# One PSUM bank more for ScalarE, single banks for VectorE: a transformer block's attention scores

## The chip, the cores and the metric

The kernel runs on one core of one Trainium2 chip. Times are device microseconds of one execution, as the median of several runs; "faster" and "slower" are told against the kernel before. The profile and the trace are of one execution of it.

## What is computed

One layer of a transformer on x of shape (8, 512, 128): layer norm, attention with 16 heads of width 8, residual sum, a second layer norm, and a mixture of 8 experts with the top 2 chosen per token and a capacity of 512 rows per expert. All data is float32. Cut to what matters here:

```python
x_h = x.reshape(b, t, h, d).transpose(0, 2, 1, 3)            # h = 16, d = 8
xw  = jnp.einsum('bhtd,hde->bhte', x_h, w_att_val)
att = jnp.einsum('bhte,bhse->bhts', xw, x_h) / jnp.sqrt(d)   # 512 x 512 per head
att = jax.nn.softmax(att, axis=-1)
vx  = (x @ wv_w.T + wv_b).reshape(b, t, h, d).transpose(0, 2, 1, 3)
o   = jnp.einsum('bhts,bhsd->bhtd', att, vx)
x   = x + o.transpose(0, 2, 1, 3).reshape(b, t, e) @ out_w.T + out_b
...
logits = jax.nn.relu(x @ rw1 + rb1) @ rw2 + rb2              # router, top 2 of 8
```

## The kernel before

**Groups and slots.** A batch b has four groups of four heads (g = 0 to 3); G = 4b + g numbers them from 0 to 31. Each group is worked through in 8 slots (j = 0 to 7), in an order written out by hand: all engines run the same double loop over G and j, and a function of G and j says what each of them does there. A softmax needs the maximum of each row of scores, and a row here lies across a partition, so the scores are made twice. First come the plain scores, queries by keys: `plain(X, u, i)` on TensorE (L404 to L416) makes 128 queries by 512 keys for head i of a pair; VectorE takes the negated maximum of the two heads of pair u (`maximum`, L827 to L833). GpSimd writes the maxima beside the queries (`maxima`, L1020 to L1028), and SyncE's queue transposes the result by DMA (L316 to L319). Then `score(G, j, i)` (L394 to L402) makes the scores with the maximum already taken off, keys on the partitions, and ScalarE takes the exponential (`exps`, L576 to L582). `values(G, st)` (L418 to L427) multiplies the probabilities by the values, four heads side by side, into one bank of its own (`acc`). The plain scores run about ten slots ahead of the scores.

**A slot on TensorE** (L488 to L505): score, plain score, score, plain score; then in every second slot the value products of the group; then the small products that a table (`SMALL`, L52 to L60) puts there: projections, transposes, the router's layers. Each entry of the table says which engine reads the result.

**PSUM.** There are eight banks of 512 floats per partition. Banks 0 to 2 take in turn what ScalarE reads (scores and small products), bank 3 is `acc`, and banks 4 to 7 are two pairs that take in turn what VectorE reads: both heads of a pair of plain scores, or one small product in the first bank of a pair. A function counts these uses in order (`turns`, L94 to L108). TensorE waits before a use until the use of the same bank before it has been read: for ScalarE's banks the one three uses back, for VectorE's the one two uses back. `act_read` and `dve_read` count what has been read, `act_full` and `dve_full` what has been written.

**Around it.** VectorE's other work of a slot stands in `side_work` (L835 to L866): dividing the heads by their sums, the residual sum, the second norm's statistics, and, from batch 2 on, the routing of the batch two before, in steps spread over the slots of g = 3, 0 and 1. GpSimd splits queries and keys into bfloat16 parts, normalises, and scatters the chosen rows to the experts. All loops over G and j run from before the first group, where only plain scores are made, to behind the last. After that come the experts, which use all eight banks by number, and a final sum.

Of the kernel before, what the change touches and what calls it, by code (L numbers as in the profile page):

```python
# [23 lines left out]
ALU = mybir.AluOpType  # L24
# [3 lines left out]
P = 128  # L28
# [16 lines left out]
SLOTS = 8  # L45
UNITS = HG * TT
PAIRS = HG * TT // 2
ACT_BANKS, BANK_ACC, BANK_PAIRS = 3, 3, 4

# [42 lines left out]
def turns():  # L94

    act, dve = {}, {}
    for G in range(FIRST, LAST):
        for j in range(SLOTS):
            if live(G, NG):
                for i in range(2):  # L100
                    act["exp", G, 2 * j + i] = len(act)
            X, u = plain_of(G, j)
            if live(X, NG):
                dve["plain", X, u] = len(dve)
            for name, reader, i, part in small_uses(G, j):
                mine = act if reader == "act" else dve
                mine[name, i, part] = len(mine)
    return act, dve  # L108
# [19 lines left out]
def build(nc, x, w_att, wv_w, wv_b, out_w, out_b, rw1, rb1, rw2, rb2, ew1, eb1, ew2, eb2, out):  # L128
# [7 lines left out]
    with ExitStack() as ctx:  # L136
# [96 lines left out]
        def act_bank(name, i, part=0):  # L233
            return ps[:, ACT_TURN[name, i, part] % ACT_BANKS, :]

        def dve_banks(name, i, part=0):
            first = BANK_PAIRS + 2 * (DVE_TURN[name, i, part] % 2)
            return ps[:, first:first + 2, :]


        att_in, raw_in, loaded, small_in = sem("att_in"), sem("raw_in"), sem("loaded"), sem("small_in")
# [41 lines left out]
        @block.sync  # L283
        def _(sp):

            sp.dma_start(x_all[:, 0, :, :], x_in[0]).then_inc(x0_in, 16)
            sp.dma_start(w_small[:, :], w_att.rearrange("h d e -> (h d) e")).then_inc(att_in, 16)
            sp.dma_start(w_raw[:, 0, :], wv_w).then_inc(raw_in, 16)
            sp.dma_start(w_raw[:, 1, :], out_w).then_inc(raw_in, 16)
            sp.dma_start(b_raw[0:NE * HC, :], eb1.rearrange("e (c p) -> (e c) p", p=P)).then_inc(bias_in, 16)  # L290
            sp.dma_start(b_raw[NE * HC:NE * HC + HC, :], rb1.rearrange("(c p) -> c p", p=P)).then_inc(bias_in, 16)
            for b in range(1, NB):
                sp.dma_start(x_all[:, b, :, :], x_in[b]).then_inc(x_rest_in, 16)

            def weights_2(e, r):
                sp.dma_start(w2[r][:, :, :], ew2[e].rearrange("(c p) n -> p c n", p=P)).then_inc(w2_in[r], 16)
                sp.dma_start(b2[r][:, :, :], eb2[bass.ds(e, 1), :].rearrange("(a b) c -> a b c", a=1)
                             .broadcast_to([P, 1, C])).then_inc(w2_in[r], 16)

            def stacked(dst):  # L300
                return dst[:, :, :].rearrange("p a (t c) -> p (a t) c", c=P)

            def flat(src):
                return src[:, :, :, :, :].rearrange("p a t i c -> p (a t i c)")

            def keys(X):
                sp.wait_ge(split_k_done, X + 1)
                need(sp, act_full, act_turn("exp", X - 4, UNITS - 1))
                sp.dma_start_transpose(stacked(ks[X % 4]), flat(ka[X % 2])).then_inc(kT_in[X % 4], 16)

            def queries(X):
                sp.wait_ge(split_done, X + 1)
                need(sp, dve_full, dve_turn("plain", X - 2, PAIRS - 1))
                sp.dma_start_transpose(stacked(qs[X % 2]), flat(qa[X % 4])).then_inc(qT_in[X % 2], 16)

            def queries_less_maxima(X):  # L316
                sp.wait_ge(m_done, X + 1)
                need(sp, act_full, act_turn("exp", X - 2, UNITS - 1))
                sp.dma_start_transpose(stacked(qm[X % 2]), flat(qa[X % 4])).then_inc(mT_in[X % 2], 16)  # L319

            def blanks(n):

                if n < NE // 2:
                    sp.dma_start(rec_d.rearrange("(p e n) r -> p e n r", p=P, n=TT)[:, 2 * n:2 * n + 2, :, :],
                                 blank[:, :, :, :].broadcast_to([P, 2, TT, REC])).then_inc(rec_blank, 16)
                else:
                    for k in range(2):
                        sp.dma_start(y_v[n - NE // 2][:, k, :, :], blank[:, 0, :, 0:C]).then_inc(y_blank, 16)

            for G in range(FIRST, LAST):  # L330
                if live(G + 3, NG):
                    keys(G + 3)
                    queries(G + 3)
                if live(G + 1, NG):
                    queries_less_maxima(G + 1)
                if G == -3:
                    sp.wait_ge(pool_c, 3)
                    sp.dma_start(rw2_s[:, :, 0:NE], rw2.rearrange("(c p) e -> p c e", p=P)).then_inc(loaded, 16)
                if live(G, NE // 2 + NB):
                    blanks(G)  # L340
                if live(G - NE // 2 - NB, 2):
                    r = G - NE // 2 - NB
                    sp.dma_start(w1[r][:, :], ew1[r]).then_inc(w1_in[r], 16)
                    weights_2(r, r)


            def rows(e, r):
                need(sp, xT_full, e - 1)
                need(sp, meta_done, e - 1)
                sp.dma_start(rec_l[r][:, :, :], rec_v[e]).then_inc(rl_in[r], 16)  # L350

            def expert(e, r):
                rows(e, r)
                need(sp, h_full, HC * (e - 1))
                sp.dma_start(w1[r][:, :], ew1[e]).then_inc(w1_in[r], 16)
                need(sp, y_bias, e - 1)
                weights_2(e, r)

            sp.wait_ge(rec_out, 16 * 2 * TT * NB)
            rows(0, 0)  # L360
            rows(1, 1)
            for e in range(2, NE):
                expert(e, e % 2)

            for r in range(2):
                sp.wait_ge(y_out[r], 16 * TT * NE // 2)
            for c in range(NB):
                sp.dma_start(f_y[c][:, :, :, :], y_v[c]).then_inc(f_in[c], 16)
            sp.wait_ge(done_out, 16 * NB)
# [3 lines left out]
        def _(pe):  # L373
# [30 lines left out]
            def plain(X, u, i):  # L404

                pair, tt = u // TT, u % TT
                if u == 0 and i == 0:
                    pe.wait_ge(*landed(kT_in, X))
                    pe.wait_ge(*landed(qT_in, X))
                if i == 0:  # L410
                    need(pe, dve_read, dve_turn("plain", X, u) - 2)
                head = slice(STACK * i, STACK * i + STACK)
                mm = pe.matmul(dve_banks("plain", X, u)[:, i, :], qs[X % 2][head, pair, tt * P:(tt + 1) * P],  # L413
                               ks[X % 4][head, pair, :], start=True, stop=True)
                if i == 1:
                    mm.then_inc(dve_full, 1)  # L416

            def values(G, st):  # L418

# [14 lines left out]
            def small(name, reader, i, part):  # L434
# [1 line left out]
                    need(pe, act_read, act_turn(name, i, part) - ACT_BANKS)  # L436
                    bank = act_bank(name, i, part)
                else:
                    need(pe, dve_read, dve_turn(name, i, part) - 2)
                    bank = dve_banks(name, i, part)[:, 0, :]  # L440
                if name == "avT":
                    pe.wait_ge(av_out, i + 1)
                    mm = token_transposes(bank, lambda tt: av[:, tt * P:(tt + 1) * P])
# [207 lines left out]
        def _(v):  # L651
# [39 lines left out]

            def read_heads(G):
                b, g = G // GB, G % GB
                t4 = dve_banks("avT", G)[:, 0, :].rearrange("p (t h c) -> p t h c", t=TT, h=HG)
                need(v, dve_read, dve_turn("avT", G - 1))
                v.wait_ge(dve_full, dve_turn("avT", G))
                v.reciprocal(inv_sum[:, :, :, :], t4[:, :, :, D:D + 1]).then_inc(inv_q, 1)  # L697
# [6 lines left out]
            def read_out(b):  # L704
                v.wait_ge(xbo_done, b + 1)
                v.wait_ge(dve_full, dve_turn("out", b))
                v.tensor_tensor(x2_all[:, b, :, :].rearrange("p t c -> p (t c)"), dve_banks("out", b)[:, 0, :],
                                x_bo[:, :, :].rearrange("p t c -> p (t c)"), ALU.add).then_inc(dve_read, 1)

            CHAIN = 24  # L710
# [1 line left out]
            def route(i, h):  # L712
# [33 lines left out]
                if h == 1:  # L746
# [2 lines left out]
                    v.wait_ge(dve_full, dve_turn("logit", i))  # L749
                    need(v, egap_done, i)  # L750
                    v.tensor_tensor(logits[:, :, :],
                                    dve_banks("logit", i)[:, 0, 0:TT * NE].rearrange("p (t e) -> p t e", t=TT),
                                    rb2_row[:, :].rearrange("p (a e) -> p a e", a=1).broadcast_to([P, TT, NE]),
                                    ALU.add).then_inc(dve_read, 1)
                elif h == 2:
# [36 lines left out]
                elif h == 16:  # L792
# [2 lines left out]
                    step(v.tensor_copy(rec[i % 2][:, :, 0, C], den[:, :]))  # L795
                    step(v.tensor_tensor(rec[i % 2][:, :, 1, C], e_gap[:, :], den[:, :], ALU.mult))
                    v.wait_ge(dve_full, dve_turn("rank", i))
                    v.tensor_tensor(pos[:, 0, :], dve_banks("rank", i)[:, 0, 0:NE], taken[:, :], ALU.add)
                    v.tensor_tensor(taken[:, :], dve_banks("rank", i)[:, 0, NE:2 * NE], taken[:, :], ALU.add)\
                     .then_inc(dve_read, 1)  # L800
                elif h == 17:
                    v.wait_ge(dve_read, dve_turn("rank", i))
# [24 lines left out]
            def maximum(X, u):  # L827
                pair, tt = u // TT, u % TT
                if u == 0:
                    need(v, m_done, X - 1)  # L830
                v.wait_ge(dve_full, dve_turn("plain", X, u))
                v.tensor_reduce(neg_max[X % 2][:, pair, tt, :, 0], dve_banks("plain", X, u), AXIS.X,  # L832
                                ALU.max, negate=True).then_inc(dve_read, 1)  # L833

            def side_work(G, j):  # L835

# [86 lines left out]
        def _(pool):  # L923
# [96 lines left out]
            def maxima(X):  # L1020

                m, into = neg_max[X % 2], qa[X % 4]
                pool.wait_ge(*landed(qT_in, X))
                pool.wait_ge(dve_read, dve_turn("plain", X, PAIRS - 1))
                pool.tensor_scalar(into[:, :, :, :, MROW:MROW + 1], m[:, :, :, :, :], 1.0, 0.0, ALU.mult, ALU.add)                    .then_inc(max_q, 1)  # L1025
                pool.wait_ge(max_q, X + 1)
                pool.tensor_tensor(into[:, :, :, :, MROW + 1:MROW + 2], m[:, :, :, :, :],
# [120 lines left out]
```

## Time and profile before

| | |
|---|---|
| time, median of 3 runs | 593.53 us (592.81 to 595.59) |
| the profiled execution's time | 594.22 us |
| its span on the core | 592.5 us |
| granted TensorE clock, mean | 0.929 |
| TensorE / VectorE / ScalarE / GpSimd busy | 84% / 71% / 59% / 52% |

The span is what the profiler shows of the core's work; the execution's time is a little longer. In the profile PE is TensorE's matmuls, PEld its weight loads, DVE VectorE, ACT ScalarE, POOL GpSimd and SP SyncE; a small q behind an engine's name is its sequencer. L413 is line 413 of the kernel. Busy shares are over the whole span; attention runs up to about 460 us, the experts behind it. The chain of waits goes back from the last instruction to whatever released each one; "issue" is time for which the profile shows no reason.

### The profile page before, as it was taken

The page shows a single profiled execution, that of the slowest core. Times are in us where ns is not written, and L with a number is a line of the kernel's source. Part 1 is how long each engine was busy: PE and PEld are TensorE (multiplying, and loading weights), DVE is VectorE, ACT ScalarE, POOL GpSimd, SP SyncE. Part 2 cuts the span into 40 slices and gives each one's busy share as a digit, 9 for nine tenths or more (in the row PEclk, how much of TensorE's full clock was granted, in tenths as well). Part 3 has the DMA queues.
Part 4 walks back from the last instruction along what each step waited for, and adds up shares of the span by engine and source line. Part 5 has one row for each costly group of instructions (what it writes and reads, how often), then busy time and mean ns, then how long its engine had stood idle before and what let it go on. Part 6 is the DMA issues. An engine that isn't in the chain of part 4 may idle for free.

```text
span 592.5 us, 9429 instructions
## 1 busy us (share of the span) xinstructions
PE 499.1 (84%) x3015; PEld 176.4 (30%) x3015; DVE 417.8 (71%) x794; ACT 347.4 (59%) x676; POOL 307.3 (52%) x648
## 2 busy tenths in 40 slices
PE   4389999999999999999999999999997513999800
PEld 2032223222323322332322233222323201777600
DVE  3898888879988996898799889979922230344425
ACT  2047787878787777777787877787785201222100
POOL 5964442753377458528853864683360642255520
PEclk9679999999999999999999999999999565999965
DMA  6356645464446526342342364143210001244138
GB/s 192 55 96 136 108 108 108 81 134 90 89 108 117 121 58 104 77 55 45 73 72 39 56 91 69 24 91 56 19 23 1 2 3 56 82 136 140 36 135 312
DMA packets 127784, 50.36 MB, mean 85 GB/s; under 512 B 105833, under 2 KB 119873, under 8 KB 127736
## 3 DMA queue, kind: packets, MB, share of 16 engines
q1 hardware_dynamic: 122936, 44.82, 36.4%
q0 software_dynamic: 3072, 2.52, 1.6%
q10 hardware_dynamic: 1728, 2.43, 1.2%
q8 instruction: 24, 0.39, 0.3%
q14 instruction: 24, 0.20, 0.1%
HBM read 13.64 MB, written 14.78 MB: 48 GB/s over the span
## 4 chain that ended last, share of the span: by engine, by line
PE 69%; DVE 13%; DMA 5%; issue 4%; ACT 4%; POOL 2%; SPq 2%; POOLq 0%; DVEq 0%; ACTq 0%
PE ps L425 18%; PE ps L401 14%; PE ps L413 10%; DVE neg_max L832 7%; PE ps L469 5%; PE ps L530 5%; PE ps L520 5%; PE ps L431 4%; ACT probs L581 3%; PE ps L459 3%; DMA probs<-expert_rows 2%; PE ps L464 2%; PE ps L478 1%; PE ps L473 1%; DMA x_all<-in_L_attn_x_dram 1%
## 5 line engine op out<-in xcount | busy, mean ns | idle before, releaser
L832 DVE TENSOR_REDUCE neg_max<-ps 128x2 f32<-128x1024 f32 x256 | 308.3, 1219 | 36.3 <-PE ps L413 34.7
L581 ACT ACTIVATE probs<-ps 128x512 f32<-128x512 f32 x512 | 273.4, 605 | 79.5 <-PE ps L401 79.4
L401 PE MATMUL ps<-qm,ks 64*128 64x512 bf16 x512 | 136.9, 386 | 7.9 <-ACT probs L581 5.5
L413 PE MATMUL ps<-ks,qs 64*128 64x512 bf16 x512 | 133.9, 386 | 10.1 <-DVE neg_max L832 9.8
L425 PE MATMUL ps<-probs,va 128*9 128x512 f32 x1024 | 133.9, 595 | 0.1
L1071 POOL DMA_INDIRECT dispatched_rows<-rec,slot x64 | 64.0, 1001 | 35.5 <-issue 28.1
L401 PEld LDWEIGHTS ps<-qm,ks 64*128 64x128 bf16 x512 | 35.8, 93 | 150.6 <-ACT probs L581 115.1
L1025 POOL TENSOR_SCALAR qa<-neg_max 128x16 bf16<-128x16 f32 x32 | 8.4, 261 | 101.8 <-DVE neg_max L832 101.8
L1112 POOL DMA_INDIRECT expert_rows<-y,meta x32 | 31.1, 971 | 45.6 <-DVE y L899 38.3
L413 PEld LDWEIGHTS ps<-ks,qs 64*128 64x128 bf16 x512 | 34.1, 95 | 37.7 <-DVE neg_max L832 23.1
L469 PE MATMUL ps<-yT,rw_s 128*128 128x512 f32 x64 | 37.0, 669 | 0.8 <-ACT yT L612 0.8
L520 PE MATMUL ps<-xT,w 128*128 128x512 f32 x64 | 31.6, 636 | 0.8 <-ACT xT L635 0.8
L530 PEld LDWEIGHTS ps<-w,hT 128*128 128x128 f32 x256 | 29.7, 192 | 5.9 <-issue 5.3
L530 PE MATMUL ps<-w,hT 128*128 128x128 f32 x256 | 30.0, 276 | 1.7 <-DVE hT L887 1.7
L425 PEld LDWEIGHTS ps<-probs,va 128*9 128x9 f32 x1024 | 15.2, 89 | 53.5 <-issue 29.6
L895 DVE TENSOR_TENSOR yb<-ps,b 128x512 f32<-128x512 f32 x8 | 5.5, 692 | 35.4 <-PE ps L530 35.4
L1031 POOL TENSOR_SCALAR ln_b<-mv_b 128x4 f32<-128x4 f32 x8 | 1.6, 201 | 51.5 <-DVE mv_b L668 51.5
L635 ACT ACTIVATE xT<-ps 128x512 f32<-128x512 f32 x8 | 4.8, 597 | 39.4 <-PE ps L511 39.4
L612 ACT ACTIVATE hid<-ps,b_hid 128x512 f32<-128x512 f32 x32 | 22.0, 688 | 7.2 <-PE ps L469 6.3
L697 DVE RECIPROCAL inv_sum<-ps 128x16 f32<-128x16 f32 x32 | 8.2, 257 | 24.7 <-PE ps L431 23.7
L625 ACT ACTIVATE av<-ps 128x512 f32<-128x512 f32 x32 | 19.3, 604 | 8.7 <-PE ps L425 8.7
L639 ACT ACTIVATE hT<-ps,b_hid 128x512 f32<-128x512 f32 x16 | 11.0, 687 | 19.0 <-PE ps L520 18.3
(132 smaller groups left out, 549.1 us busy)
## 6 DMA issues: line engine op xcount, KB each, us to landing
expert_rows<-blank SPq DMA_DIRECT2D x16, 256.0 KB, 3.0
w<-in_L_ffn_ew_dram SPq DMA_DIRECT2D x16, 256.0 KB, 2.7
probs<-expert_rows SPq DMA_DIRECT2D x8, 512.0 KB, 7.4
dispatched_rows<-blank SPq DMA_DIRECT2D x4, 520.0 KB, 3.1
rec_l<-dispatched_rows SPq DMA_DIRECT2D x8, 260.0 KB, 3.9
x_all<-in_L_attn_x_dram SPq DMA_DIRECT2D x8, 256.0 KB, 5.3
out_dram<-probs ACTq DMA_DIRECT2D x8, 256.0 KB, 4.5
dispatched_rows<-rec,slot POOLq DMA_INDIRECT x64
```

The source lines that it names most:

```text
L401: pe.matmul(act_bank("exp", G, 2 * j + i), ks[G % 4][head, pair, st * P:(st + 1) * P], qm[G % 2][head, pair, :], start=True, stop=True).th ...
L413: mm = pe.matmul(dve_banks("plain", X, u)[:, i, :], qs[X % 2][head, pair, tt * P:(tt + 1) * P], ks[X % 4][head, pair, :], start=True, stop ...
L425: mm = pe.matmul(acc[32 * h:32 * h + D + 1, :], va[G // GB % 3][:, st, HG * (G % GB) + h, :], probs[:, st, h, :], start=(st == 0), stop=(s ...
L431: mm = pe.transpose(bank[:, tt * P:(tt + 1) * P], tile(tt), ident[:, :])
L469: mm = pe.matmul(bank, rw1_s[:, part * P:(part + 1) * P], yT[:, :], start=True, stop=True)
L520: pe.matmul(ps[:, 2 + c, :], w1[r][:, c * P:(c + 1) * P], xT[r][:, :], start=True, stop=True).then_inc(h_full, 1)
L530: mm = pe.matmul(ps[:, 6 + r, n * C:(n + 1) * C], hT[r][:, c, n * P:(n + 1) * P], w2[r][:, c, :], start=(c == 0), stop=(c == HC - 1))
L581: act.activation(probs[:, st, 2 * pair + i, :], act_bank("exp", G, 2 * j + i), ACT.Exp, scale=SCALE).then_inc(act_read, 1)
L612: act.activation(dst, src, func, bias=bias).then_inc(act_read, 1)
L832: v.tensor_reduce(neg_max[X % 2][:, pair, tt, :, 0], dve_banks("plain", X, u), AXIS.X, ALU.max, negate=True).then_inc(dve_read, 1)
L1071: pool.indirect_dma_start(out=rec_d, out_offset=bass.IndirectOffsetOnAxis(ap=slot[k % 2][:, c, tt, :].bitcast(U32), axis=0), in_=rec[k % 2 ...
L1112: pool.indirect_dma_start(out=y_d, out_offset=bass.IndirectOffsetOnAxis(ap=meta[r][:, n, 1:2].bitcast(U32), axis=0), in_=y[r][:, n, :], in ...
```

## The change

ScalarE's uses get four banks (0 to 3), `acc` moves to bank 4, and VectorE's uses get three single banks (5 to 7). Each head's plain score is a use of its own: TensorE waits before each of them, signals after each of them, and VectorE takes two maxima of 128 x 512 where it took one of 128 x 2 x 512. The places that counted pairs (`PAIRS - 1`) count heads (`UNITS - 1`), and the small products that VectorE reads take one bank of the three.

```diff
-ACT_BANKS, BANK_ACC, BANK_PAIRS = 3, 3, 4
+ACT_BANKS, BANK_ACC, DVE_BANKS = 4, 4, 3
...
-                dve["plain", X, u] = len(dve)
+                for i in range(2):
+                    dve["plain", X, 2 * u + i] = len(dve)
...
-        def dve_banks(name, i, part=0):
-            first = BANK_PAIRS + 2 * (DVE_TURN[name, i, part] % 2)
-            return ps[:, first:first + 2, :]
+        def dve_bank(name, i, part=0):
+            return ps[:, BANK_ACC + 1 + DVE_TURN[name, i, part] % DVE_BANKS, :]
...
-                if i == 0:
-                    need(pe, dve_read, dve_turn("plain", X, u) - 2)
+                need(pe, dve_read, dve_turn("plain", X, 2 * u + i) - DVE_BANKS)
                 head = slice(STACK * i, STACK * i + STACK)
-                mm = pe.matmul(dve_banks("plain", X, u)[:, i, :], qs[X % 2][head, pair, tt * P:(tt + 1) * P],
-                               ks[X % 4][head, pair, :], start=True, stop=True)
-                if i == 1:
-                    mm.then_inc(dve_full, 1)
+                pe.matmul(dve_bank("plain", X, 2 * u + i), qs[X % 2][head, pair, tt * P:(tt + 1) * P],
+                          ks[X % 4][head, pair, :], start=True, stop=True).then_inc(dve_full, 1)
...
-                    need(pe, dve_read, dve_turn(name, i, part) - 2)
-                    bank = dve_banks(name, i, part)[:, 0, :]
+                    need(pe, dve_read, dve_turn(name, i, part) - DVE_BANKS)
+                    bank = dve_bank(name, i, part)
...
-                v.wait_ge(dve_full, dve_turn("plain", X, u))
-                v.tensor_reduce(neg_max[X % 2][:, pair, tt, :, 0], dve_banks("plain", X, u), AXIS.X,
-                                ALU.max, negate=True).then_inc(dve_read, 1)
+                for i in range(2):
+                    v.wait_ge(dve_full, dve_turn("plain", X, 2 * u + i))
+                    v.tensor_reduce(neg_max[X % 2][:, pair, tt, i, :], dve_bank("plain", X, 2 * u + i), AXIS.X,
+                                    ALU.max, negate=True).then_inc(dve_read, 1)
```

## Rows read from the trace of the kernel before

**Rows 1.** The page, busy us, share of the span, instructions of each engine.

```profile
PE 499.1 (84%) x3015; PEld 176.4 (30%) x3015; DVE 417.8 (71%) x794; ACT 347.4 (59%) x676; POOL 307.3 (52%) x648
```

**Rows 2.** The page, the chain that ended last, share of the span by line.

```profile
PE ps L425 18%; PE ps L401 14%; PE ps L413 10%; DVE neg_max L832 7%; PE ps L469 5%; PE ps L530 5%; PE ps L520 5%; PE ps L431 4%; ACT probs L581 3%; PE ps L459 3%; DMA probs<-expert_rows 2%; PE ps L464 2%; PE ps L478 1%; PE ps L473 1%; DMA x_all<-in_L_attn_x_dram 1%
```

**Rows 3.** The chain in order of time, first groups: start us, us, what.

```profile
51.56 0.56 PE ps L401 x2
...
52.12 0.60 ACT probs L581
52.72 0.05 issue
52.77 0.39 PE ps L401
53.15 0.22 PE ps L413
53.37 0.98 PE ps L425 x8
```

**Rows 4.** The same chain, batch 5, g = 3.

```profile
341.10 0.32 PE ps L401
341.42 0.22 PE ps L413
341.64 0.06 PE ps L401
341.69 0.21 PE ps L413
...
343.47 0.33 PE ps L401 x2
343.80 0.21 PE ps L413 x2
...
344.60 0.33 PE ps L401
344.93 0.21 PE ps L413
345.14 0.27 PE ps L401
345.41 0.22 PE ps L413
```

**Rows 5.** VectorE's timeline: start us, us, line, operation, operands, count, idle before.

```profile
324.90 3.48 DVE L832 TENSOR_REDUCE neg_max<-ps 128x2 f32<-128x1024 f32 x3
...
354.54 1.22 DVE L832 TENSOR_REDUCE neg_max<-ps 128x2 f32<-128x1024 f32 x1
...
364.15 1.23 DVE L832 TENSOR_REDUCE neg_max<-ps 128x2 f32<-128x1024 f32 x1 [0.41 <-PE ps L413]
...
376.72 1.21 DVE L832 TENSOR_REDUCE neg_max<-ps 128x2 f32<-128x1024 f32 x1
```

**Rows 6.** The chain in order of time, where it leaves VectorE.

```profile
323.53 1.15 DVE neg_max L832
...
324.72 0.39 PE ps L413
```

**Rows 7.** VectorE's groups by line and form: busy, mean ns, idle before, releaser.

```profile
L832 DVE TENSOR_REDUCE neg_max<-ps 128x2 f32<-128x1024 f32 x256 | 308.3, 1219 | 36.3 <-PE ps L413 34.7
L729 DVE TENSOR_REDUCE top<-logits 128x4 f32<-128x32 f32 x16 | 2.9, 178 | 0.1
```

**Rows 8.** The chain in order of time, warm-up.

```profile
23.11 12.54 DVE neg_max L832 x11
```

**Rows 9.** Timelines of GpSimd and TensorE; landing of the transposed queries (us).

```profile
367.46 0.26 POOL L1025 TENSOR_SCALAR qa<-neg_max 128x16 bf16<-128x16 f32 x1 [5.10 <-DVE neg_max L832]
...
375.61 0.41 PE L401 MATMUL ps<-qm,ks 64*128 64x512 bf16 x2
...
DMA to landing us min/median/max: 3.0/3.1/5.1
```

More of the change, by code:

```diff
@@ L312, in queries @@
                 sp.wait_ge(split_done, X + 1)
-                need(sp, dve_full, dve_turn("plain", X - 2, PAIRS - 1))
+                need(sp, dve_full, dve_turn("plain", X - 2, UNITS - 1))
                 sp.dma_start_transpose(stacked(qs[X % 2]), flat(qa[X % 4])).then_inc(qT_in[X % 2], 16)
@@ L693, in read_heads @@
                 b, g = G // GB, G % GB
-                t4 = dve_banks("avT", G)[:, 0, :].rearrange("p (t h c) -> p t h c", t=TT, h=HG)
+                t4 = dve_bank("avT", G).rearrange("p (t h c) -> p t h c", t=TT, h=HG)
                 need(v, dve_read, dve_turn("avT", G - 1))
@@ L706, in read_out @@
                 v.wait_ge(dve_full, dve_turn("out", b))
-                v.tensor_tensor(x2_all[:, b, :, :].rearrange("p t c -> p (t c)"), dve_banks("out", b)[:, 0, :],
+                v.tensor_tensor(x2_all[:, b, :, :].rearrange("p t c -> p (t c)"), dve_bank("out", b),
                                 x_bo[:, :, :].rearrange("p t c -> p (t c)"), ALU.add).then_inc(dve_read, 1)
@@ L751, in route @@
                     v.tensor_tensor(logits[:, :, :],
-                                    dve_banks("logit", i)[:, 0, 0:TT * NE].rearrange("p (t e) -> p t e", t=TT),
+                                    dve_bank("logit", i)[:, 0:TT * NE].rearrange("p (t e) -> p t e", t=TT),
                                     rb2_row[:, :].rearrange("p (a e) -> p a e", a=1).broadcast_to([P, TT, NE]),
@@ L797, in route @@
                     v.wait_ge(dve_full, dve_turn("rank", i))
-                    v.tensor_tensor(pos[:, 0, :], dve_banks("rank", i)[:, 0, 0:NE], taken[:, :], ALU.add)
-                    v.tensor_tensor(taken[:, :], dve_banks("rank", i)[:, 0, NE:2 * NE], taken[:, :], ALU.add)\
+                    v.tensor_tensor(pos[:, 0, :], dve_bank("rank", i)[:, 0:NE], taken[:, :], ALU.add)
+                    v.tensor_tensor(taken[:, :], dve_bank("rank", i)[:, NE:2 * NE], taken[:, :], ALU.add)\
                      .then_inc(dve_read, 1)
@@ L1023, in maxima @@
                 pool.wait_ge(*landed(qT_in, X))
-                pool.wait_ge(dve_read, dve_turn("plain", X, PAIRS - 1))
+                pool.wait_ge(dve_read, dve_turn("plain", X, UNITS - 1))
                 pool.tensor_scalar(into[:, :, :, :, MROW:MROW + 1], m[:, :, :, :, :], 1.0, 0.0, ALU.mult, ALU.add)                    .then_inc(max_q, 1)
```

## The prediction

> **What bounds the kernel now.** I read the busy shares first: TensorE 84% of the span, VectorE 71%, ScalarE 59% [rows 1]. Then the chain of waits, grouped by line: its largest entries are TensorE's value products (L425), scores (L401) and plain scores (L413). VectorE's maxima (L832) hold 7% and ScalarE's exponentials (L581) 3% [rows 2]. So ScalarE's banks can be in the way for about 3% of the span at most, some 18 us, and VectorE is the second engine. Then the chain in order of time, to see where each of the two decides. Three kinds of stretch appear.
>
> In the first groups (G = 0 to 2), where TensorE has no small products, two slots take 2.65 us: an exponential ends, the score that waited for its bank runs (0.39), a plain score ends 0.22 later, the value products take 0.98, the next scores 0.56, then the chain passes through another exponential of 0.60 [rows 3]. That is a loop over ScalarE's three banks, and the chain passes through such an exponential eight times up to 76 us, and three times more up to 150 us (one stands in the rows).
>
> In the second half of each batch's groups (g = 2, 3) TensorE alone carries the chain. A normal slot has its four score products in pairs, 0.33 + 0.22 = 0.55 us. Twice per batch the pairs come apart while a score waits for an exponential: one such slot takes 1.03, the other 0.81 [rows 4], an excess of 0.48 and 0.26.
>
> In g = 0 and 1 of batches 2 to 7 VectorE also does the routing steps. From 354.54 to 376.72 it runs 14 maxima with side work between them, and waits for TensorE once for 0.41 [rows 5]; the chain in those groups goes over to VectorE, and TensorE's plain score at 324.72 starts just when a maximum ends [rows 6]. The pattern recurs with each of these batches.
>
> **The change, part by part.** It leaves every product and exponential as it is. It moves one bank from VectorE to ScalarE, and cuts 256 maxima over two banks into 512 over one.
>
> *Price of a cut maximum.* No 512-element reduce is in the trace. One of 1024 takes 1.219 us, one of 32 takes 0.178 [rows 7]: 1.05 ns per element, so I estimate 0.68 for 512. Maxima in a row begin every 1.14 us (11 in 12.54 [rows 8]; three in 3.48 [rows 5]), 0.08 less than one lasts. With the same overlap two cut maxima hold VectorE for 2 x (0.68 - 0.08) = 1.20 us, 0.06 more than one pair. Bounds: 0 (the same 1024 elements must be read, which excludes a gain) and 2 x 0.68 - 1.14 = 0.22 with no overlap. I take 0.06, as the consecutive maxima, which carry semaphore waits too, are the nearest rows. The Trainium skill (Vector Engine (DVE) Microarchitecture Reference, Measured stream behaviour on trn2) gives about 75 ns per VectorE instruction after overlap. By that figure the 95 cut pairs counted below would cost an estimated 1.4 us more in sum than by the rows. Where TensorE leads, the price costs nothing: VectorE stands idle 36.3 us before its maxima, 34.7 of them for plain scores [rows 7].
>
> *A new wait.* Before, the plain scores of pair u wait once, until maximum u-2 is done. With three single banks the first still waits for that, but the second now waits for the first half of u-1. Behind it in TensorE's queue stand the value products, small products, next scores, and through those ScalarE. So TensorE may run half a pair less ahead.
>
> *Warm-up* (23 to 36 us, VectorE alone in the chain): 11 x 0.06 = 0.7, and half a pair less lead before TensorE goes on, 0.6: +1.3.
>
> *First groups.* The fourth bank takes the exponential out of the loop. But the new wait closes a loop of its own: first half of a maximum ends, wake-up 0.05, second plain score 0.39, value products 0.98, next scores and first plain score 0.55, wake-up 0.04, half maximum 0.68: 2.69 us for two slots, against 2.65 now. I cost the eight loops up to 76 us at nothing; what is late next is the half maximum. In the three waits behind them, where small products make the period longer than that loop, the gain is real: 3 x 0.6 = -1.8.
>
> *Batches 2 to 7, each.* VectorE's stretch: 14 x 0.06 = +0.84, of which the 0.41 us idle in it hides 0.41, since TensorE loses its waits for ScalarE there and comes earlier. Leaving the stretch: at 324.72 TensorE may now write only one bank and needs the next half maximum, which begins at 324.90 [rows 5, 6] and ends at about 325.58, plus 0.06: its second plain score goes from 324.94 (0.22 behind the first) to 325.64, +0.70. TensorE's stretch: the two split slots close up, -0.74. Sum 0.84 - 0.41 + 0.70 - 0.74 = +0.39; six batches +2.3.
>
> *Costed at nothing:* the transposing DMAs behind the last maximum of a group. GpSimd waits for that maximum and starts at 367.46; the scores that need its result begin at 375.61 [rows 9]. Between lie two GpSimd steps of 0.26 us, a DMA issue and a landing of 3.1 us, so about 4 us are free; I count on 3; a maximum that is 1 us late is covered, one 4 us late is not. SP's queue waits for the same events as before. The expert stage addresses banks by number after everything has drained. The ends after the last maximum (431 us) are ScalarE's own work, not its waits for banks.
>
> *Sum:* 594.2 (the profiled execution's time; its span is 592.5) + 1.3 - 1.8 + 2.3 = 596.0. That execution lies 0.7 above the median of 593.5, so 595.3 against the median.
>
> **Rivals.** What a measurement of this kernel can tell from no change is about 0.5%, 3 us.
>
> *Faster: ScalarE's bank is worth its full wait.* For it: eleven chain waits for exponentials before 150 us, and VectorE with slack in the early groups. Against: the loop of 2.69 us just derived. If the second plain score, once released, takes the 0.22 of a following product and not the 0.39 of a first one [rows 3], the loop is 2.52 and shorter than ScalarE's. Then 11 x 0.6 = 6.6 come off early, the lead lost at the end of VectorE's stretch vanishes too, each batch gives 0.43 - 0.74 = -0.31, and with +0.7 in the warm-up: 594.2 - 6.6 - 1.9 + 0.7 = 586.4, less 0.7 is 585.7; half of it 590. Chance 0.27.
>
> *Slower: VectorE pays the fixed part in full.* Place: the 11 + 6 x 14 = 95 pairs in VectorE's stretches. It decides from about 0.09 us per pair: (0.09 - 0.06) x 95 = 3 us over the forecast. Without overlap (0.22) it is 95 x 0.16 = +15: 610; half way 603. For it: in 14 maxima VectorE waited once [rows 5], so nothing there hides more work. Against: overlap in every row of maxima. The Trainium skill (Advanced Engine Details and Errata, The Read-Write Bubble) says that between VectorE instructions the memory latency is exposed, and names reading several banks with one instruction as a remedy; this change takes that remedy back. The 0.08 overlap in rows 8 shows part of the latency hidden. Chance 0.33, together with the lead being worth more than 0.70 per batch.
>
> *No change that can be told (the forecast):* one wait is exchanged for another, and the fourth bank does not do what it is given for, as TensorE stops at a plain score before it can use it. Chance 0.40.
>
> **The numbers.** The likeliest case gives 595.3, its own range 592 to 598. Down to 587 it takes in most of the faster case, up to 606 the middle of the slower one; beyond lie about 0.1 at each end.
>
> **What would show it.** Right: 512 maxima of about 0.68 us, in a row every 0.60; in the first groups TensorE's chain passes through L832 in place of L581, two slots still near 2.7 us; waits of L401 for exponentials much fewer, waits of L413 for maxima more and longer; VectorE's busy time up by some 15 us (256 x 0.06), most of it beside TensorE; g = 2, 3 without split slots. Wrong: maxima in a row every 0.68 or more (slower case); the early groups shorter than 11.4 us, with no chain through maxima (faster case); scores that wait for the transposed queries, which would say that the free 3 us were not there.

## The result, and the profile after

The change makes the kernel a little faster: 591.97 us against 594.46 (medians of 20 runs each), ratio 0.9962 with a 95% interval of 0.9948 to 0.9977. The profiled execution took 591.89 us, its span is 590.2 (592.5 before). A gain of 0.4% is small, but it lies on the other side of zero from the forecast of 595.3.

Line numbers in the changed kernel are a little lower: the plain scores are L412 (L413 before), the maxima L830 (L832), the exponentials L578 (L581), the value products L422 (L425), the head transposes L428 (L431).

The page of the changed kernel: busy time, then two lines of the chain that ended last, then the maxima's group.

```profile
PE 486.8 (82%) x3015; PEld 174.8 (30%) x3015; DVE 430.7 (73%) x1050; ACT 346.7 (59%) x676; POOL 307.1 (52%) x648
...
PE 59%; DVE 26%; DMA 5%; issue 4%; POOL 3%; SPq 2%; ACT 1%; POOLq 0%; DVEq 0%; ACTq 0%
DVE neg_max L830 17%; PE ps L422 14%; PE ps L412 11%; PE ps L401 8%; PE ps L466 5%; PE ps L527 5%; PE ps L517 5%; PE ps L428 3%; DMA probs<-expert_rows 2%; PE ps L456 2%; PE ps L470 1%; PE ps L475 1%; DMA x_all<-in_L_attn_x_dram 1%; POOL dispatched_rows L1069 1%; DVE stat_a L660 1%
...
L830 DVE TENSOR_REDUCE neg_max<-ps 128x1 f32<-128x512 f32 x512 | 323.8, 682 | 25.8 <-PE ps L412 25.6
```

Against [rows 1, 2]: VectorE is busy 12.9 us more, the maxima's share of the chain has grown from 7% to 17%, and the exponentials are gone from the lines. A cut maximum takes 0.682 us. VectorE's timeline in the warm-up has eight in a row:

```profile
27.75 4.87 DVE L830 TENSOR_REDUCE neg_max<-ps 128x1 f32<-128x512 f32 x8
```

That is one every (4.87 - 0.68) / 7 = 0.60 us. For a pair, the eleven maxima in 12.54 us of [rows 8] are ten starts and one whole maximum, (12.54 - 1.22) / 10 = 1.13 (the prediction divided by 11 and had 1.14). A cut pair costs 1.20 - 1.13, or 0.06 to 0.07 us more.

The chain in the first groups, start and length in us, where [rows 3] had the exponential:

```profile
47.53 0.70 DVE neg_max L830
48.23 0.04 issue
48.27 0.39 PE ps L412
48.66 0.97 PE ps L422 x8
49.64 0.33 PE ps L401 x2
49.96 0.22 PE ps L412 x2
50.19 0.02 issue
50.21 0.70 DVE neg_max L830
```

From one half maximum to the next through the second plain score, the value products and the next plain score is 50.21 - 47.53 = 2.68 us for two slots. In g = 3 of batch 5, where [rows 4] show two split slots, the same slots of the changed kernel are whole (0.55 and 0.60 in place of 0.81 and 1.03):

```profile
339.94 0.33 PE ps L401 x2
340.27 0.22 PE ps L412 x2
...
343.18 0.33 PE ps L401 x2
343.50 0.27 PE ps L412 x2
```

Where the chain leaves VectorE [rows 6], TensorE's first plain score is released, a small product and two scores later the second is released in its turn, and only then do the value products run:

```profile
321.82 0.61 DVE neg_max L830
...
322.48 0.39 PE ps L412
322.87 0.59 PE ps L451 x4
323.45 0.33 PE ps L401 x2
323.78 0.21 PE ps L412
...
324.00 0.39 PE ps L412
324.39 0.98 PE ps L422 x8
```

To see where the time went I use one event that comes once per group, the transposes of the head outputs. The table has the start of the first, and then the time from one to the next, read from TensorE's timeline of each profiled execution. "Four steps" are those of batch 4, from g = 0 to 1, 1 to 2, 2 to 3 and 3 to the next 0. The last six columns are experiments of the next section.

| us | before | change | e1 | e2 | e7 | e4 | e8 | e10 |
|---|---|---|---|---|---|---|---|---|
| first transpose | 54.27 | 57.69 | 55.41 | 54.17 | 54.35 | 57.34 | 57.59 | 54.47 |
| next two steps | 22.93 | 22.80 | 22.92 | 22.93 | 22.93 | 20.81 | 23.00 | 21.35 |
| g 0 to 1 | 13.12 | 12.96 | 13.37 | 12.59 | 12.59 | 13.28 | 12.59 | 12.58 |
| g 1 to 2 | 13.04 | 13.74 | 13.49 | 13.08 | 13.21 | 16.07 | 12.93 | 13.07 |
| g 2 to 3 | 13.59 | 12.98 | 13.59 | 13.58 | 13.59 | 13.95 | 13.02 | 13.02 |
| g 3 to 0 | 13.79 | 13.45 | 13.79 | 13.80 | 13.79 | 13.80 | 13.35 | 13.35 |
| last two steps | 20.94 | 19.02 | 20.94 | 20.94 | 20.93 | 19.01 | 19.02 | 19.01 |

Change against before, over the whole attention: +3.4 up to the first transpose, -0.1 in the next two steps, -2.4 from there to g = 0 of batch 2, -1.5 from there to g = 2 of batch 7 (one step alone, from g = 2 to 3 of batch 3, took 14.85 us in the kernel before, with a wait for transposed queries in it, and 12.98 in the change), -1.9 in the last two steps. Sum -2.6; the span shows -2.3. The batches differ: batch 3 is 1.8 us shorter, batches 2 and 4 are 0.4, batch 5 is as before, and batch 6 is 1.3 longer. All these are from one profiled execution of each kernel.

### The profile page after: what moved, and what is told of

It reads as the page before. It is cut to its first block, busy times and chain, and to the rows that moved or that the text cites. A ratio compares the mean times of both kernels' runs of the same rounds, so it can differ in the third digit from the quotient of the medians.

```text
span 590.2 us, 9684 instructions
## 1 busy us (share of the span) xinstructions
PE 486.8 (82%) x3015; PEld 174.8 (30%) x3015; DVE 430.7 (73%) x1050; ACT 346.7 (59%) x676; POOL 307.1 (52%) x648
## 4 chain that ended last, share of the span: by engine, by line
PE 59%; DVE 26%; DMA 5%; issue 4%; POOL 3%; SPq 2%; ACT 1%; POOLq 0%; DVEq 0%; ACTq 0%
DVE neg_max L830 17%; PE ps L422 14%; PE ps L412 11%; PE ps L401 8%; PE ps L466 5%; PE ps L527 5%; PE ps L517 5%; PE ps L428 3%; DMA probs<-expert_rows 2%; PE ps L456 2%; PE ps L470 1%; PE ps L475 1%; DMA x_all<-in_L_attn_x_dram 1%; POOL dispatched_rows L1069 1%; DVE stat_a L660 1%
## 5 line engine op out<-in xcount | busy, mean ns | idle before, releaser
L830 DVE TENSOR_REDUCE neg_max<-ps 128x1 f32<-128x512 f32 x512 | 323.8, 682 | 25.8 <-PE ps L412 25.6
L578 ACT ACTIVATE probs<-ps 128x512 f32<-128x512 f32 x512 | 272.7, 605 | 74.3 <-PE ps L401 74.2
L412 PE MATMUL ps<-ks,qs 64*128 64x512 bf16 x512 | 136.4, 392 | 27.0 <-DVE neg_max L830 26.6
L422 PE MATMUL ps<-probs,va 128*9 128x512 f32 x1024 | 133.9, 595 | 1.0 <-ACT probs L578 1.0
L401 PE MATMUL ps<-qm,ks 64*128 64x512 bf16 x512 | 112.3, 386 | 0.1
L1069 POOL DMA_INDIRECT dispatched_rows<-rec,slot x64 | 64.0, 1000 | 37.4 <-issue 29.9
L412 PEld LDWEIGHTS ps<-ks,qs 64*128 64x128 bf16 x512 | 37.3, 95 | 91.3 <-DVE neg_max L830 76.9
L401 PEld LDWEIGHTS ps<-qm,ks 64*128 64x128 bf16 x512 | 30.0, 93 | 115.3 <-ACT probs L578 80.6
L422 PEld LDWEIGHTS ps<-probs,va 128*9 128x9 f32 x1024 | 15.2, 88 | 39.2 <-issue 26.9
```

The lines of the kernel that those rows point to most:

```text
L401: pe.matmul(act_bank("exp", G, 2 * j + i), ks[G % 4][head, pair, st * P:(st + 1) * P], qm[G % 2][head, pair, :], start=True, stop=True).th ...
L412: pe.matmul(dve_bank("plain", X, 2 * u + i), qs[X % 2][head, pair, tt * P:(tt + 1) * P], ks[X % 4][head, pair, :], start=True, stop=True). ...
L422: mm = pe.matmul(acc[32 * h:32 * h + D + 1, :], va[G // GB % 3][:, st, HG * (G % GB) + h, :], probs[:, st, h, :], start=(st == 0), stop=(s ...
L578: act.activation(probs[:, st, 2 * pair + i, :], act_bank("exp", G, 2 * j + i), ACT.Exp, scale=SCALE).then_inc(act_read, 1)
L830: v.tensor_reduce(neg_max[X % 2][:, pair, tt, i, :], dve_bank("plain", X, 2 * u + i), AXIS.X, ALU.max, negate=True).then_inc(dve_read, 1)
L1069: pool.indirect_dma_start(out=rec_d, out_offset=bass.IndirectOffsetOnAxis(ap=slot[k % 2][:, c, tt, :].bitcast(U32), axis=0), in_=rec[k % 2 ...
```

## The experiments

Ratios are to the kernel before on the same chip, with 95% intervals. First the change was taken apart: cut maxima alone (e1), then single banks without moving one (e2), one bank more moved (e3), and the wait's place in TensorE's order (e4).

**e1, only the cut.** The kernel before, with

```diff
-                v.tensor_reduce(neg_max[X % 2][:, pair, tt, :, 0], dve_banks("plain", X, u), AXIS.X,
-                                ALU.max, negate=True).then_inc(dve_read, 1)
+                for i in range(2):
+                    ins = v.tensor_reduce(neg_max[X % 2][:, pair, tt, i, :], dve_banks("plain", X, u)[:, i, :], AXIS.X,
+                                          ALU.max, negate=True)
+                ins.then_inc(dve_read, 1)
```

> The kernel before, banks, waits and signals as they were; only each maximum over two banks is cut into two over one bank each, and the second one signals. Theory A (a cut pair costs VectorE 0.06 us more, and VectorE's stretches, 11 pairs in the warm-up and 14 in each of six batches, show it): +0.7 in the warm-up and up to +0.8 per batch, of which idle time hides up to 0.4: 3 to 6 us slower than the kernel before, ratio 1.005 to 1.010. Rival B (the price is covered everywhere but in the warm-up): 0.999 to 1.002. Both: maxima of 0.68 us, in a row every 0.60.

Measured: 598.96 us, 1.0089 (1.0067 to 1.0112), maxima of 0.683. Theory A holds: the price is paid, 1.1 us up to the first transpose and 0.25 + 0.45 = 0.70 in VectorE's two steps of a batch; six batches and the warm-up make 5.3 us. (Of the 1.1, some 0.7 come where TensorE still runs at its lower clock, as the account of the warm-up below shows for the change.) So the change must win some 8 us elsewhere.

**e2, single banks, three for ScalarE and four for VectorE.** The changed kernel with

```diff
-ACT_BANKS, BANK_ACC, DVE_BANKS = 4, 4, 3
+ACT_BANKS, BANK_ACC, DVE_BANKS = 3, 3, 4
```

> The changed kernel with ScalarE's banks back at three and VectorE's at four single ones. Theory A (what the change wins comes from ScalarE's fourth bank: split slots close, and the last groups run shorter): all that is lost again, so slower than the kernel before by 2 to 5 us, ratio 1.003 to 1.008; the last two groups as long as before (12.5 and 8.5 us from one transpose of the head outputs to the next), but the groups in which the chain goes over from VectorE to TensorE without the extra 0.7 us. Rival B (what it wins comes from the finer release of VectorE's banks): 0.994 to 0.998, as the change or better.

Measured: 590.56 us, 0.9955 (0.9935 to 0.9976). Theory A falls: without ScalarE's fourth bank the kernel is as fast as with it. Its details hold, though: the last two steps are back at 20.94, the split slots are back (13.58 and 13.80), and the step from g = 1 to 2 has lost the extra 0.66. The win is in the step from g = 0 to 1, 0.53 below the kernel before and 0.78 below e1. VectorE's timelines of e1 and of e2 show the place. e1:

```profile
312.71 0.16 DVE L799 TENSOR_TENSOR taken<-ps,taken 128x8 f32<-128x8 f32 x1
313.29 1.29 DVE L833 TENSOR_REDUCE neg_max<-ps 128x1 f32<-128x512 f32 x2 [0.41 <-PE ps L413]
...
319.98 0.29 DVE L701 TENSOR_TENSOR o_tok<-ps,inv_sum 128x128 f32<-128x128 f32 x1
320.47 1.29 DVE L833 TENSOR_REDUCE neg_max<-ps 128x1 f32<-128x512 f32 x2 [0.19 <-PE ps L413]
```

and e2:

```profile
307.60 0.16 DVE L796 TENSOR_TENSOR taken<-ps,taken 128x8 f32<-128x8 f32 x1
307.77 1.29 DVE L830 TENSOR_REDUCE neg_max<-ps 128x1 f32<-128x512 f32 x2
...
314.21 0.29 DVE L698 TENSOR_TENSOR o_tok<-ps,inv_sum 128x128 f32<-128x128 f32 x1
314.42 1.28 DVE L830 TENSOR_REDUCE neg_max<-ps 128x1 f32<-128x512 f32 x2
```

With pairs of banks VectorE waits for a plain score behind a small product that it has read itself (the rank product, the head transposes); with single banks the scores are there.

**e3, five and two.** `ACT_BANKS, BANK_ACC, DVE_BANKS = 5, 5, 2`.

> The changed kernel with five banks for ScalarE and two single ones for VectorE. Theory A (TensorE's lead over VectorE is what a bank is worth there): the first plain score of a pair now waits for the first half of the pair before, the second for its second half; the loop of two slots in the first groups becomes 0.05 + 0.39 + 0.97 + 0.55 + 0.04 + 0.60 + 0.68 = 3.28 us against 2.69, and slots with head transposes longer still: 20 to 45 us slower than before, ratio 1.03 to 1.08. Rival B (only ScalarE's banks count): as the change or faster, below 1.000.

Measured: 652.79 us, 1.0993 (1.0958 to 1.1028). Theory A holds in kind, but undersized the loss: the first transpose comes at 68.44 us, 14.2 later than before, where TensorE's plain scores still last 0.6 us at 55 to 59 us; the two steps of the first groups take 27.58 us, 13.8 per group, where four loops of 3.28 and a head transpose would make 13.7, and the batch is longer in every group (15.74, 14.58, 14.37 and 15.03 us).

**e4, the value products ahead of the second plain score.**

```diff
                     for i in range(2):
                         if live(G, NG):
                             score(G, j, i)
+                        if i == 1:
+                            if j == 1 and live(G - 1, NG):
+                                values(G - 1, TT - 1)
+                            elif j % 2 and j > 1 and live(G, NG):
+                                values(G, (j - 3) // 2)
                         if live(X, NG):
                             plain(X, u, i)
-                    if j == 1 and live(G - 1, NG):
...
```

> The changed kernel with the value products moved ahead of the second plain score of their slot, so that a wait of that plain score no longer holds them. Theory A (the loop half maximum, second plain score, value products, next plain score holds the first groups at 2.68 us for two slots, and the same place loses 0.7 us where the chain leaves VectorE): two slots in the first groups fall to 2.4 to 2.5, the groups in which the chain leaves VectorE lose the 0.7: 3 to 6 us faster than the change, ratio 0.986 to 0.991 to the kernel before. Rival B (VectorE's throughput alone holds these stretches): as the change, 0.995 to 0.998; rival C (a product of 32 columns' tiles between two scores costs TensorE their pairing, about 0.2 us per value product, 128 of them): slower than the change by up to 20 us where TensorE leads.

Measured: 609.33 us, 1.0266 (1.0243 to 1.0289), so none of the three as a whole. The loop of the first groups is broken as theory A has it: 20.81 us for the two steps, 2.0 less than the change. But VectorE's steps of each later batch are longer (16.07 in place of 13.74 in the table's batch, 14.5 in others), and in that step TensorE's timeline has a plain score that waits 1.49 us for a maximum:

```profile
276.78 0.39 PE L412 MATMUL ps<-ks,qs 64*128 64x512 bf16 x1 [1.49 <-DVE neg_max L831]
```

That wait is not the lost pairing of rival C; why VectorE falls behind there was not followed. Behind the wait, the granted clock is 0.50 from 278.3 to 281.3 us, against 1.00 around it, so the 16.07 us hold more than the wait itself. Rival C holds where TensorE leads: the steps from g = 2 to 3 and to the next 0 are 0.97 and 0.35 longer than in the change, and two slots of g = 2, behind 285 us, take 3.32 us against 3.11, which is the rival's 0.2 per value product.

**e5, e6, e7: which side of single banks wins.** All three are e2 with one or both of these edits: e5 the first, e6 the second, e7 both. With both, plain scores start and are read by whole pairs, as in e1, and the small products have one bank instead of two. One thing more differs from e1: each maximum still signals by itself, where e1 signals once per pair.

```diff
-                need(pe, dve_read, dve_turn("plain", X, 2 * u + i) - DVE_BANKS)
+                if i == 0:
+                    need(pe, dve_read, dve_turn("plain", X, 2 * u + 1) - DVE_BANKS)
...
-                    v.wait_ge(dve_full, dve_turn("plain", X, 2 * u + i))
+                    v.wait_ge(dve_full, dve_turn("plain", X, 2 * u + 1))
```

> The kernel with three banks for ScalarE and four single ones for VectorE (0.9955), but TensorE waits, before the first plain score of a pair, until the banks of both are free, and not before the second. Theory C (what single banks win is that a small product read by VectorE takes one bank, where it took a pair, so that the pair behind it need not wait; VectorE no longer stands idle 0.4 us behind the rank product and 0.2 behind a head transpose): nothing is lost, ratio to the kernel before 0.994 to 0.998. Rival D (the second bank's release by halves is what wins): the 8 us between this and the kernel with cut maxima alone (1.0089) are lost again, 1.004 to 1.010.

> The same kernel with three and four banks, but VectorE waits, before the first maximum of a pair, until both plain scores are written. Theory C (single banks for small products): nothing is lost, 0.994 to 0.998. Rival E (that a maximum may begin when the first of the two plain scores is there is what wins): 1.003 to 1.010.

> Both of these together: the plain scores are written and read by whole pairs as in the kernel with cut maxima alone, and only the small products take one bank of four. Theory C: within 1 us of the kernel with three and four banks, 0.994 to 0.999. Rivals D and E, or both by halves: 1.004 to 1.010.

Measured: e5 591.40 us, 0.9951 (0.9929 to 0.9974); e6 590.65, 0.9944 (0.9925 to 0.9963); e7 591.82, 0.9967 (0.9947 to 0.9987). Theory C holds, and rivals D and E fall as they were put: neither the later start of a pair nor the later reading of it loses the win. What lies between e1 (1.0089) and e7 is worth 1.2%, some 7 us. In e7's timeline VectorE goes on behind the rank product at once, as in e2:

```profile
308.12 0.16 DVE L797 TENSOR_TENSOR taken<-ps,taken 128x8 f32<-128x8 f32 x1
308.27 1.29 DVE L831 TENSOR_REDUCE neg_max<-ps 128x1 f32<-128x512 f32 x2
```

But release by halves has a part in it. Counting the uses of the two kernels in order, a plain pair in e7 waits for just what it waits for in e1, except the 48 pairs directly behind a small product: there e1 needs both maxima of the pair ahead of that product, e7 only the first, as the small product left one bank of the four free. (Most small products, too, wait for a first half maximum where they waited for both.) The rows behind the rank product show it. In e1 the plain score starts when the second maximum has ended (310.13 + 2.45 = 312.58):

```profile
310.13 2.45 DVE L833 TENSOR_REDUCE neg_max<-ps 128x1 f32<-128x512 f32 x4
312.64 0.39 PE L413 MATMUL ps<-ks,qs 64*128 64x512 bf16 x1
```

In e7 it starts before that (306.71 + 1.28 = 307.99):

```profile
306.71 1.28 DVE L831 TENSOR_REDUCE neg_max<-ps 128x1 f32<-128x512 f32 x2
307.79 0.38 PE L413 MATMUL ps<-ks,qs 64*128 64x512 bf16 x2
```

So the single bank of a small product wins half a pair of lead together with the signal per half. That signal, with small products that take a pair, was not run, and how much it would win alone stays open.

**e8, e9, e10: one bank by stage.** Bank 3 is `acc` again, and bank 4 belongs to ScalarE or VectorE by group and slot; before each use TensorE waits for the last use of that bank, whoever read it. The rule of e8, then what e9 and e10 add to it:

```diff
+def four(G, j):
+    g = G % GB
+    return g == 3 or (g == 2 and j >= 3) or G >= NG - 2
...
-    return g == 3 or (g == 2 and j >= 3) or G >= NG - 2
+    return G >= 0 and (g == 3 or (g == 2 and j >= 3) or G >= NG - 2)
...
-    return G >= 0 and (g == 3 or (g == 2 and j >= 3) or G >= NG - 2)
+    return G >= 0 and (g == 3 or (g == 2 and j >= 3) or G >= NG - 2 or G in (1, 2))
```

e10 also puts the value products ahead of the second plain score, as e4 does, in G = 1 and 2 alone.

> One bank is shared out by stage: ScalarE has it from slot 3 of g = 2 to the end of g = 3 and in the last two groups, VectorE at all other times; uses, signals and maxima as in the changed kernel. Theory (the fourth bank is worth 0.6 and 0.35 us to ScalarE in g = 2 and 3 and 1.9 us in the last two groups; to VectorE 0.4 and 0.7 in g = 0 and 1 and 3.5 us up to the first head transpose): both are kept, so 590.6 - 1.9 - 6 x 0.9 = 583, ratio 0.980 to 0.987. Rival (the stages are coupled by GpSimd's queue, whose chain from the routing to the transposed queries comes up in the chain of waits once VectorE is faster): 0.988 to 0.995.

> As the kernel with one bank shared out by stage, which by its rule gave ScalarE the bank in the groups before the first as well; here VectorE keeps it there. Theory (half a pair less lead costs the warm-up 3.4 us, where 1.3 were forecast): the first head transpose comes at 54 us, not 57.6, nothing else moves, so 584 to 585, ratio 0.982 to 0.986. Rival (the early lead is given back where GpSimd's chain holds the scores): 0.987 to 0.991.

> As the run before it in this call, and in the groups G = 1 and 2, which have no small product but the head transposes, ScalarE has the bank too and the value products go ahead of the second plain score. Theory (the loop half maximum, second plain score, value products, next plain score is what holds these groups at 11.4 us; with the value products out of it they took 10.4): 2.0 us less than that run, ratio 0.979 to 0.983. Rival (the gain is given back before the next group is done): as that run.

Measured: e8 587.61 us, 0.9893 (0.9856 to 0.9931); e9 587.17, 0.9893 (0.9862 to 0.9924); e10 584.79, 0.9835 (0.9810 to 0.9861). In e8's table both gains stand side by side, 12.59 and 12.93 for VectorE's steps and 13.02 and 13.35 for TensorE's, and the ratio lies in the rival's range, not in the theory's 0.980 to 0.987. Up to the first transpose nothing is gained (57.59), as the rule of e8 gives ScalarE the bank in the groups before the first as well. A part goes where the rival has it: the steps from g = 2 to 3 of batches 3 and 6 take 14.4 us, with waits of 1.3 and 1.4 us for transposed queries, and the chain of e8 runs, between 325 and 334 us, through GpSimd, a DMA issue and the transposed queries:

```profile
328.56 0.44 POOL qa L1042
...
329.01 1.23 SPq L352
...
330.33 3.32 DMA qm<-qa
```

e9 has its first transpose at 54.30, as expected, and its profiled execution is the fastest of its six runs (583.89 us; the others go up to 590.90); over all runs the earlier start can't be told from e8, so this stays open. e9's ratio, too, lies in its rival's range. e10 is faster than both kernels of this case, and than e8 and e9 by their medians, just short of its theory's 0.979 to 0.983; its two early steps take 21.35 against 23.00, 1.65 less where 2.0 were expected.

## Why the prediction was wrong

By its steps, in its order.

- *Price of a cut maximum:* right. 0.68 us, one every 0.60, 0.06 to 0.07 more per pair. e1 shows the price by itself, 5.3 us, against the 95 x 0.06 = 5.7 that the prediction's counts make. The prediction let idle time hide 0.41 of it in each batch and so kept 0.7 + 6 x 0.43 = 3.3; in e1, where TensorE comes no earlier, 0.70 of the 0.84 per batch shows.
- *The new wait:* the step that failed. "So TensorE may run half a pair less ahead" is true between plain scores, as the hand-over (13.74 against 13.08 in e2) shows. But the prediction took the small products as they were. In the kernel before, one that VectorE reads took a turn of a whole pair; in the changed kernel it takes one bank. With the signal per half, the pair behind each of them may start half a pair earlier, and VectorE waits less or not at all. With four banks this is worth 7 us (e7 against e1). The description of the kernel before has such a product "in the first bank of a pair"; the empty second bank was the thing to price, and VectorE's idle 0.41 us in [rows 5] was its mark, which the prediction put down to ScalarE's waits. It stands right behind the reading of a rank product, in the kernel before:

```profile
363.58 0.15 DVE L799 TENSOR_TENSOR taken<-ps,taken 128x8 f32<-128x8 f32 x1
```

In the change, with three banks, 0.20 of the wait is left there:

```profile
308.89 0.16 DVE L796 TENSOR_TENSOR taken<-ps,taken 128x8 f32<-128x8 f32 x1
309.25 1.29 DVE L830 TENSOR_REDUCE neg_max<-ps 128x1 f32<-128x512 f32 x2 [0.20 <-PE ps L412]
```

The 0.19 behind the head transpose are gone. The two savings against e1, 0.21 + 0.19 = 0.40 us, are about all of the change's lead over e1 in the step from g = 0 to 1 (12.96 against 13.37).

- *Batches 2 to 7:* forecast +0.39 each, measured -0.41 in batch 4 (53.13 against 53.54). The terms for the hand-over (+0.70, measured +0.66 against e2) and the split slots (-0.74, measured -0.95 against e2: 12.98 + 13.45 in place of 13.58 + 13.80) were near; VectorE's stretch, forecast at +0.43, gave -0.16 from g = 0 to 1 in place of a loss. Over all six batches the stretch was forecast at +2.6, and the step from g = 0 to 1 gave -1.6; the hand-over was forecast at +4.2, and the step from g = 1 to 2 gave +4.0; the split slots gave -4.0 in batches 2 to 6, forecast -3.7, though with the wait of batch 3 in it. So the stretch makes up 4.2 us of the error, about as much as the whole error of the forecast; the other misses, below, cancel among themselves, and that is luck.
- *First groups:* right. The loop over the half maximum was forecast at 2.69 us and measured at 2.68; the eight loops gave 0.1 us, forecast nothing. (The loop that [rows 3] show adds up to 2.80 in the kernel before, not the prediction's 2.65, so a little was there to win.) The groups behind them gave 2.4, forecast 1.8.
- *Warm-up:* right in kind, mis-sized: +1.3 forecast, +3.4 measured. e1, which pays the price alone, loses 1.1; e2, e5, e6 and e7, with four banks, lose between nothing and 0.7; the change, e4 and e8, with three, lose 3.1 to 3.4. On TensorE's timeline the three small products there start 1.0, 1.7 and 3.1 us later than before. The half pair of lead was counted once; that it is lost at each of the first two is a reading that was not tried by itself. The 1.4 us between the second and the third have another mark: TensorE's clock. In the kernel before, it is granted 0.50, the lower of its two levels, from 30 to 36 us, with plain scores of 0.61, and 1.00 from 38 to 40, with plain scores of 0.39:

```profile
36.24 1.82 PE L459 MATMUL ps<-w_qv,zT 128*128 128x256 f32 x4
37.99 0.39 PE L413 MATMUL ps<-ks,qs 64*128 64x512 bf16 x2
```

In the change the plain scores behind the same product still last 0.61, as at the lower clock:

```profile
37.97 2.07 PE L456 MATMUL ps<-w_qv,zT 128*128 128x256 f32 x4
39.98 0.61 PE L412 MATMUL ps<-ks,qs 64*128 64x512 bf16 x2
```

They last 0.39 only from 43.0 us on. Before the rise, TensorE's last clear waits for a maximum ended at 33.4 us in the kernel before (0.52 us long) and at 37.4 in the change (0.36). Whether the lost lead holds the clock down so long, no run shows.

- *The end, costed at nothing:* wrong, -1.9 us. It was taken as ScalarE's own work. In all kernels with four or more banks for ScalarE there the last two steps are 1.9 us shorter or a little more, in all with three they are as before; TensorE's waits for exponentials there were waits for banks.
- *GpSimd's cover:* held in the change: weight loads of the scores wait 4.5 us in five places for transposed queries, 5.9 in five before. The cover of 3 us was not there in every batch, though: in batch 3 of the kernel before the scores themselves wait 1.5 us. In e8 the next gain runs into it (2.9 us in three places).
- *The rivals:* the faster one named the wrong ground, ScalarE's bank: e2 is as fast without it. The forecast's balance (one wait exchanged for another) holds for the bank itself: moving it costs VectorE what it brings ScalarE. The Trainium skill (Advanced Engine Details and Errata, The Read-Write Bubble) lists reading several PSUM banks with one instruction as a remedy, and by e1 that remedy is worth 0.9% here; single banks for the small products win it back in another place.

## What to carry to other kernels

When buffers are regrouped, price every user of the ring (the banks that are used in turn), also those that use it rarely: a small product that takes a double buffer costs the big ones behind it the lead that its empty half would give. An idle gap of the busiest engine behind such a use is the sign. And where two engines want the same bank at different stages, a bank that changes hands by stage can keep both gains, which a fixed share only trades.

## What the runs showed of the hardware

Two VectorE maxima in a row over one PSUM bank start 0.599 us apart, two over two banks 1.132 (4.19 / 7 and 11.32 / 10, from the rows named above). An estimate from these two is 1.04 ns per element and 0.065 us fixed. The Trainium skill (Vector Engine (DVE) Microarchitecture Reference, Measured stream behaviour on trn2) has about 75 ns fixed for back-to-back instructions; here it comes out nearer 65, and the measurement decides.
